# Attention with a longer lead of the row maxima: 24 rows ahead, seven rows in each quad of the first pair

## The diff under test

The 28 row products ahead of the columns become 24 (16 on side 0 and 8 on side 1). Each of the first eight quads has seven row products (side 0 has 3 and side 1 has 4), where it was 7, 7, 6, 6, 5, 5, 4, 4, so that 80 rows in place of 72 are through when pair 1's columns begin; quads with rows end at quad 52 in place of 54. The last four V pieces are issued in halves of 256 columns, behind 4, 4, 4, 4, 2, 2, 2 and 2 rows. In one step of the two sides a heavy half is issued first, then a row, then a light half. The two warming products ahead of each of the last 12 early rows go, and the last row products of each of the first eight quads get two each, written to the row's own bank after it is free.

```diff
-FIRST_ROWS = (16, 12)
-EXTRA_ROWS = {0: (1, 2), 1: (1, 2), 2: (1, 1), 3: (1, 1), 4: (0, 1), 5: (0, 1)}
+FIRST_ROWS = (16, 8)
+EXTRA_ROWS = {g: (1, 2) for g in range(8)}
...
     for _pair in zip(*_lanes):
-        for _side, _item in enumerate(_pair):
-            if _item and _item[0] == "row":
+        _step = [(_item, _side) for _side, _item in enumerate(_pair) if _item]
+        for _item, _side in sorted(_step, key=lambda x: ("heavy", "row", "light").index(x[0][0])):
+            if _item[0] == "row":
                 LANES[-1].append(("row", len(ROW_ORDER)))
                 ROW_ORDER.append(row_of(_side, _made[_side]))
                 _made[_side] += 1
-            elif _item:
+            else:
                 LANES[-1].append(_item)
...
-ROWS_AHEAD = (4, 4, 4, 4)
+ROWS_AHEAD = (4, 4, 4, 4, 2, 2, 2, 2)
 FILL = 2
+FILL_ROWS = 80
...
-            def row_product(n):
+            def row_product(n, fill=0):
...
                 if n >= RRING:
                     pe.wait_ge(row_free, n - RRING + 1)
+                keep_warm(fill, ring[n % RRING])
...
                 if kind == "V" and k >= V_FIRST:
-                    for _ in range(ROWS_AHEAD[k - V_FIRST]):
-                        row_product(next(rows))
-                    values(k)
+                    for half in range(2):
+                        for _ in range(ROWS_AHEAD[2 * (k - V_FIRST) + half]):
+                            row_product(next(rows))
+                        values(k, (half,))
                     continue
...
             for n in rows:
-                keep_warm(FILL, ring[3])
                 row_product(n)

             for g in range(TAIL):
-                for what, n in LANES[g]:
+                for i, (what, n) in enumerate(LANES[g]):
                     if what == "row":
-                        row_product(n)
+                        row_product(n, FILL if i > 10 and n < FILL_ROWS else 0)
```

## What the kernel has to compute

```python
def attn(x, Wq, Wk, Wv, Wo):            # x (2, 2048, 256), 16 heads of 16
    q, k, v = (split_heads(x @ W) for W in (Wq, Wk, Wv))
    qc, kc = q - mean(q), k - mean(k)                        # over the head's 16 features
    cov = einsum('bhsd,bhtd->bhst', qc, kc) / D
    scores = cov + var(q)[..., :, None] * var(k)[..., None, :] / D
    return merge_heads(softmax(scores) @ v) @ Wo

def ffn(x):                             # ternary weights with a scale for each output
    h = silu(lin(x, w1)) * lin(x, w2)   # 256 -> 1024
    h = gelu(lin(gelu(lin(h, h1)), h2)) # 1024 -> 1024, twice
    return lin(h, w3)                   # 1024 -> 256

x = layernorm(x + attn(x)); x = layernorm(x + ffn(x))
```

## Baseline

| what | value |
|---|---|
| time, median of 3 runs | 354.16 us (352.94 to 355.04) |
| time of the profiled execution | 356.07 us |
| its span (slowest core, core 2) | 354.2 us |
| spans of the eight cores | 345.1 to 354.2 us |
| PE / DVE / ACT / POOL busy | 93% / 67% / 62% / 14% |
| mean granted TensorE clock, core 2 | 0.964 |
| chain of waits: PE / DVE / DMA / ACT | 72% / 11% / 9% / 3% |
| of it, the DMA of the maxima into Q | 7% |

### One profiled run, no edit

The page is one execution under the profiler, slowest core; times in us unless marked ns, Lnnn a source line. Parts: engine busy times, 40 slices in busy tenths (PEclk is TensorE's granted clock), DMA queues, the critical chain, the costliest instruction groups (busy, mean ns, idle before and its releaser), DMA issues.

```text
span 354.2 us, 5179 instructions; the slowest of 8 cores (345.1 to 354.2 us)
## 1 busy us (share of the span) xinstructions
PE 327.8 (93%) x1919; PEld 160.7 (45%) x1919; DVE 237.3 (67%) x430; ACT 218.5 (62%) x438; POOL 47.8 (14%) x80
## 2 busy tenths in 40 slices
PE   5999999999799898997997999999979999999994
PEld 3345542222133232321321323354557888888884
DVE  4875589899599898995995999991155711211225
ACT  1687204256588787995885989888755633324253
POOL 9638002102111112111111110000000000000000
PEclk9899999599899999998998999999999999999998
DMA  7665835596667666658567553000000000000001
GB/s 184 217 206 141 237 112 189 152 240 193 192 174 226 175 190 173 192 139 218 154 197 216 163 156 143 0 2 1 2 4 2 0 0 2 0 0 0 2 1 59
DMA packets 22689, 41.21 MB, mean 116 GB/s; under 512 B 7574, under 2 KB 13934, under 8 KB 22662
## 3 DMA queue, kind: packets, MB, share of 16 engines
q0 software_dynamic: 7008, 23.74, 23.2%
q1 hardware_dynamic: 15654, 17.11, 17.1%
HBM read 24.32 MB, written 4.95 MB: 83 GB/s over the span
## 4 chain that ended last, share of the span: by engine, by line
PE 72%; DVE 11%; DMA 9%; ACT 3%; SPq 3%; issue 2%; ACTq 0%
PE ps_row L1011 21%; PE ps_sum L897 14%; DVE part_max L670 8%; PE ps_col L874 8%; DMA Q<-max_part 7%; PE ps_row L845 6%; PE ps_col L801 5%; PE ps_col L827 4%; PE ps_row L874 4%; SPq L399 3%; PE ps_col L885 2%; PE ps_row L914 2%; DMA x_in<-in_x_keys 2%; PE ps_col L1011 2%; ACT probs L565 2%
## 5 line engine op out<-in xcount | busy, mean ns | idle before, releaser
L670 DVE TENSOR_REDUCE part_max<-ps_row 128x1 f32<-128x512 f32 x256 | 159.7, 684 | 27.3 <-PE ps_row L845 25.5
L565 ACT ACTIVATE probs<-ps_col 128x512 f32<-128x512 f32 x202 | 106.1, 602 | 45.1 <-PE ps_col L874 41.2
L845 PE MATMUL ps_row<-K,Q 54*128 54x512 bf16 x256 | 90.4, 411 | 3.8 <-DVE part_max L670 2.8
L874 PE MATMUL ps_col<-Q,K 54*128 54x512 bf16 x324 | 78.8, 397 | 9.3 <-DMA Q<-max_part 9.3
L897 PE MATMUL ps_sum<-probs,V 128*17 128x512 f32 x512 | 70.4, 623 | 0.7 <-ACT probs L565 0.7
L874 PEld LDWEIGHTS ps_col<-Q,K 54*128 54x128 bf16 x324 | 26.8, 97 | 78.5 <-ACT probs L565 39.7
L1011 PE MATMUL ps_row<-hid,weights 128*128 128x512 f32 x256 | 59.9, 398 | 0.0
L1011 PEld LDWEIGHTS ps_row<-hid,weights 128*128 128x128 f32 x256 | 48.5, 190 | 11.2
L760 DVE TENSOR_TENSOR hid<-raw,hid 128x512 fp32r<-128x512 f32 x24 | 16.6, 690 | 48.5 <-ACT hid L624 48.4
L874 PE MATMUL ps_row<-Q,K 54*128 54x512 bf16 x108 | 43.5, 403 | 0.8 <-ACT probs L565 0.8
L623 ACT ACTIVATE raw<-ps_row,scale 128x512 f32<-128x512 f32 x16 | 11.0, 687 | 37.9 <-PE ps_row L1011 37.9
(11 more groups left out here) (98 smaller groups left out, 292.5 us busy)
## 6 DMA issues: line engine op xcount, KB each, us to landing
weights<-w_stage POOLq DMA_DIRECT2D x22, 512.0 KB, 5.7
w_stage<-in_ffn_h POOLq DMA_DIRECT2D x16, 512.0 KB, 5.0
K<-k_rows SPq DMA_DIRECT2D x16, 216.0 KB
k_rows<-stage SPq DMA_DIRECT2D x8, 384.0 KB, 5.6
w_stage<-in_ffn_w POOLq DMA_DIRECT2D x6, 512.0 KB, 5.0
K<-k_rows SPq DMA_DIRECT2D x16, 144.0 KB
x_in<-in_x_keys SPq DMA_DIRECT2D x4, 512.0 KB, 8.6
K<-k_rows SPq DMA_DIRECT2D x16, 72.0 KB
```

Source lines behind the costliest of these rows:

```text
L565: nc.scalar.activation(probs[g % 2][:, e, :], col_bank[COL_BANK[4 * g + e]][:, :], ACT.Exp).then_inc(exp_done, 1)
L670: nc.vector.reduce_max(part_max[:, p, side, tile, c:c + 1], ps_row[:, n % RRING * BANK:(n % RRING + 1) * BANK], AX_X).then_inc(row_free, 1)
L845: nc.tensor.matmul(ps_row[:, n % RRING * BANK:(n % RRING + 1) * BANK], Q[p % SLOTS][side][rows, tile:NQ:QT], K[p % SLOTS][side][rows, c * ...
L874: nc.tensor.matmul(col_bank[COL_BANK[k]][:, :], K[p % SLOTS][side][rows, tt * P:(tt + 1) * P], Q[p % SLOTS][side][rows, :], start=(half == ...
```

## Measured

New time over old: 1.051, so slower.

The changed kernel takes 373.4 us (median of four runs, 369.9 to 380.1) against 354.6 us before: a ratio of 1.051, with a 95% interval of 1.041 to 1.061. It is clearly slower. The forecast was 351.5 us in a range of 346 to 358, and was wrong in sign and size.

A forecast was written before the change was run, and what follows sets the result against it. Row-product quads were taken as paced by VectorE's row maxima and TensorE together. From 354.2 us, 2 us (20.4 us regained, about 18.5 given back) and 0.6 us in the first pair came off: near 351.5 us, range 346 to 358.

The forecast's parts named there:

- the waits for the maxima at the boundaries go: At five pair boundaries, doubling the rows' lead to four quads readies maxima about 10 us ahead, hiding issue and 4.43 us DMA.
- a new wait of some 3.4 us arises in the middle of five pairs: Mid pair, rows wanted about 10.1 us after the slot is free wait for loads landing at 13.1 us; 17 us in all.
- The landing: Reload of a slot: the last of twelve loads lands like the 4.43 us maxima DMA, 13.1 us after the start.
- the old waits had cost 20.4 us: Forty quads took 121.6 us against 101.2 at 2.53 us each; the 20.4 us were boundary waits and lower clock.
- the lower clock behind the new waits would cost 1 to 2 us in all: TensorE after the five new mid-pair waits: a lower clock adds 1 to 2 us, about 18.5 us with the waits.
- The strongest way to slower: Loads land a little after 13.1 us and each mid-pair wait drops TensorE's clock, 1.2 us more each: 358 us; slower 0.24.
- the three terms: Pairs with row products: forty quads at 2.53 us (101.2 us), new mid-pair waits (17 us), lower clock (1 to 2 us).
- columns would begin near 53 us: Front of the kernel: V halves hide under the maxima, so columns begin near 53 us in place of 58.24.
- the first pair end about 0.6 us earlier than before: First pair: 56 rows in place of 44 take 34.8 us against 31.9, ending near 89.5, 0.6 us earlier, if warming holds the clock.

## Review

### Why the prediction was wrong

The main cause. Eight more row products in the first pair mean that rows of the next pair to be loaded are wanted four quads after its slot is free, in place of six. The twelve loads start when the slot is free and, in the slowest core, are in 13.3 to 15.3 us later. So TensorE, and with it VectorE and ScalarE, stands almost still for about 4 us in the middle of each of five pairs, and runs at half its clock behind the wait (granted clock 0.50 for 4 us). One pair takes 27.2 us in place of 23.0, which over five pairs is the measured loss (the last group sum of the median core starts 20.6 us later). With the lead alone added to the kernel before the time was 375.7 us (ratio 1.057); with the lead alone taken out of the changed one it was 355.8 us (0.996); with the lead kept and the eight loads that the row products need issued ahead of the other four, the ratio was 0.982.

Point by point:

- That the waits for the maxima at the boundaries go: right. The largest wait for a DMA in the kernel before, for the maxima in Q, no longer appears in the chain.
- That a new wait of some 3.4 us arises in the middle of five pairs, 17 us in all: right in place and number, and near in size. The slowest core waited 18.5 us in five waits, the median core 19.9 us. The landing was the part that was undersized: it was taken from the 4.43 us of a 1 KB store of the maxima, and the last load of a crowd of twelve took 5.6 to 7.6 us.
- That the old waits had cost 20.4 us, all of which would come back: this step failed, and it turned the sign. The 20.4 us were the distance of 40 quads at 2.53 us from what the slowest core took, and they were read as waits and clock. But 2.53 us is not the step of every quad. With the loads that the rows need issued first, a pair without any wait for a DMA took 21.2 us and not 20.2, two of its eight steps being 3.02 us, and the first distance between reloads took 23.5 us. So 5 to 7 us of the 20.4 were neither waits nor clock. And the slowest core was not like the others. Over the eight cores the kernel before took 23.0 us a pair, and one core already ran at the floor, its reloads 21.25 us apart in three of four. TensorE's waits for the maxima themselves were 5.7 to 11.8 us. The gain on offer on a typical core was at most 9 us (1.8 us in each of five pairs); the run that took nearly all waits away got 22.2 us a pair, and its last group sum came 4.3 us earlier than in the kernel before.
- That the lower clock behind the new waits would cost 1 to 2 us in all: this term failed too. With TensorE kept busy by products of ones in the waits, and the stops as long in sum as before, the time fell by 6.0 us and the last group sum came 8.2 us earlier. The strongest way to slower that the prediction gave had named this, with 1.2 us a pair and 358 us; it was about 1.6 us a pair, on top of a smaller gain.
- Added up for one pair: the forecast was 20.2 for the quads, 3.4 for the wait and 0.3 for the clock, 23.9 us. Measured was 22.2 us with nearly no waits, 25.7 with a stop of 3.85 us and the clock held, and 27.2 as changed. So the three terms are 22.2, 3.5 and 1.5.
- That columns would begin near 53 us, and the first pair end about 0.6 us earlier than before: the start was right, the end was not. In the median core they begin at 53.8 in place of 58.2, but the first pair's slot is free at 90.6 us, 0.4 us later than before. The 56 rows of that pair take 36.7 us, not 34.8. That is little beside the 20 us behind it. In the slowest core of the profiled execution they take 42.0 us.

The Trainium skill, in "TensorE: Matmul & The Clock Gate", under "HAM oscillation — how this bites in real kernels", describes a loop in which TensorE waits for a DMA in every round and starts each round at the low clock again. This case's trace agrees: the granted clock was 0.50 in the 4 us behind a wait of 3.8 us, and 1.00 when the wait was filled with products. In that loop the products of a round take less time than the wait. Here they filled some 23 us between two waits, and the clock fell all the same.

The loads' time is mostly issue. The last of twelve is issued 8.5 us after the first begins (149.00 to 157.46), of 13.3 us to landing. The Trainium skill, in "DMA: Bandwidth & Descriptors", under "Issuing engines are not separate DMA queues", says that issuing from several engines saves only the time of the issue, "which is usually small relative to the DMA itself". In this pair the issue was the larger part, 8.5 us against 4.8 (13.3 less 8.5). Whether a second issuing engine would bring the landing forward was not tried.

### What to carry to other kernels

A longer lead of one consumer is paid for by its supplier: before rows are moved ahead, write down when the buffer that they read is free, how long its reload takes from first issue to last landing, and when the moved work will want it. Take the floor of a stage from the core that waits least, over whole periods and not from one step, and the gain on offer from the median core, not from the slowest. A wait of TensorE of some 4 us costs more than its length; price the clock behind it from a stretch that shows it.

### What the runs showed that was not expected

- The part of the loads that the rows need (eight DMAs of twelve) is enough: with it issued first, the longer lead is a gain of 1.8% over the kernel before. The lead was not wrong in itself; it needed the order of the loads. On the median core 4.3 us of that show at the last group sum.
- The landing of the last load varied from 5.6 to 7.6 us in the slowest core of the changed kernel, with 512 KB transfers of weights on the same DMA engines. In three of its eight cores the last of these transfers was issued before the fifth reload began. Two of them didn't wait for that reload at all and one waited 0.4 us. In one of the two the row product that uses the slot comes 10.1 us after the first load is issued, and nothing holds it:

```profile
204.64 0.53 POOL L466 DMA_DIRECT2D weights<-w_stage  x1 [4.01 <-DMA w_stage<-in_ffn_w]
...
205.87 0.28 SPq L366 DMA_DIRECT2D K<-k_rows  x1
...
215.97 0.12 PEld L848 LDWEIGHTS ps_row<-K,Q 54*128 54x128 bf16 x2
```

With the lead alone five cores were of this kind, and each had four waits in place of five. As far as the fifth reload shows, then, the wait needs both, the longer lead and the weights beside the loads. No run moved the weight transfers, so that is not shown for the other four.

- With TensorE kept busy in the waits, four cores show in the chain of the first pair a load of K that took about 10 us from its issue, the longest 10.91 (from 70.27).
- In the first pair of the changed kernel one core of eight stood still for 2.05 us without a wait that the profile shows, and then ran at the half clock. Timeline of TensorE in that core:

```profile
77.84 0.38 PE L877 MATMUL ps_col<-Q,K 54*128 54x512 bf16 x1
...
80.27 0.59 PE L848 MATMUL ps_row<-K,Q 54*128 54x512 bf16 x1 [2.05 <-issue]
...
82.49 0.61 PE L793 MATMUL ps_row<-warm 128*128 128x256 bf16 x2
```

That core's first slot was free at 96.28 us where the median is 90.6, and it was the slowest of the execution. The warming products then ran at half speed too, ahead of the rows that VectorE waited for. What held TensorE for these 2 us is not known.
